# Node numbers as bytes for the transposed one-hots of a graph network kernel

**Profile.** One profiled execution on the slowest core, in us unless ns is written; L12 is line 12 of the kernel. 1 busy time (PEld: TensorE's weight loads), 2 busy tenths in 40 slices (PEclk: granted clock), 3 DMA queues, 4 the chain that ended last, 5 costly groups with the idle time before them and its releaser, 6 DMA issues. The chain is left out here.

```text
span 18275.4 us, 254484 instructions
## 1 busy us (share of the span) xinstructions
PE 8835.1 (48%) x56921; PEld 6925.0 (38%) x56922; DVE 10749.0 (59%) x22252; ACT 1715.8 (9%) x4211; POOL 10107.0 (55%) x10273
## 2 busy tenths in 40 slices
PE   0005202445444444444454456556466656664666
PEld 0005202444443444434444445555323632461246
DVE  8897003555554555545555566666645764676467
ACT  0000000000000000000000011111132023103310
POOL 0777753777746777737777547777302710460055
PEclk9999995555555555555555566666555865685577
DMA  0000003444433434334433433333488749845984
GB/s 7 1 1 1 1 24 76 105 104 105 104 70 99 104 105 105 103 65 105 104 104 104 81 91 99 99 99 99 94 220 231 228 101 220 245 156 136 220 252 124
DMA packets 1622828, 2006.95 MB, mean 110 GB/s; under 512 B 424249, under 2 KB 1153267, under 8 KB 1622248
## 3 DMA queue, kind: packets, MB, share of 16 engines
q0 software_dynamic: 427520, 861.25, 19.9%
q1 hardware_dynamic: 970140, 732.93, 12.9%
q10 hardware_dynamic: 224784, 409.31, 9.5%
HBM read 1441.41 MB, written 443.43 MB: 103 GB/s over the span
## 5 line engine op out<-in xcount | busy, mean ns | idle before, releaser
L1429 POOL DMA_INDIRECT arena<-gat_table,idx_stage x5280 | 5200.4, 985 | 2380.8 <-issue 1647.2
L2132 POOL DMA_INDIRECT arena<-edge_rows,idx_stage x1488 | 1488.2, 1000 | 3635.7 <-ACT idx_stage L2120 3191.1
L1357 PE MATMUL ps_sum<-arena 128*128 128x100 f32 x14080 | 3066.5, 407 | 502.5 <-DVE arena L1737 414.3
L1357 PEld LDWEIGHTS ps_sum<-arena 128*128 128x128 f32 x14080 | 2904.1, 314 | 570.9 <-issue 570.9
L1352 DVE TENSOR_TENSOR acc<-acc,ps_sum 128x100 f32 x7040 | 1808.4, 257 | 1435.6 <-issue 465.8
L2050 PE MATMUL ps_rows<-arena 128*128 x5280 | 1750.2, 420 | 1195.6 <-issue 841.9
L1313 POOL DMA_INDIRECT arena<-kv_table,idx_stage x1760 | 1757.7, 999 | 763.7 <-issue 563.2
L1544 PE MATMUL ps_dst<-arena 128*128 x5280 | 758.0, 189 | 2621.0 <-DVE arena L1343 2405.4
L633 POOL DMA_INDIRECT edge_pairs<-pair_stage,place_stage x1664 | 1599.2, 961 | 719.3 <-issue 506.2
L2014 DVE CAST acc<-ps_rows 128x1152 bf16<-128x1152 f32 x660 | 896.1, 1358 | 1447.7 <-PE ps_rows L2050 1447.7
L1544 PEld LDWEIGHTS ps_dst<-arena 128*128 128x128 bf16 x5280 | 549.4, 104 | 2939.6 <-issue 2787.5
(11 more groups left out here) (299 smaller groups left out, 9897.1 us busy)
## 6 DMA issues: line engine op xcount, KB each, us to landing
edge_rows<-acc SPq DMA_DIRECT2D x660, 592.0 KB, 5.4
arena<-arena SPq DMA_DIRECT2D x660, 400.0 KB
dloc_rows<-dloc_row_dram ACTq DMA_DIRECT2D x889, 256.0 KB
acc<-dloc_row_dram ACTq DMA_DIRECT2D x672, 256.0 KB
arena<-gat_table,idx_stage POOLq DMA_INDIRECT x5280
arena<-kv_table,idx_stage POOLq DMA_INDIRECT x1760
edge_pairs<-pair_stage,place_stage POOLq DMA_INDIRECT x1664, 2.1
arena<-edge_rows,idx_stage POOLq DMA_INDIRECT x1488
```

Of the source, the lines that this page charges most:

```text
L1357: last = nc.tensor.matmul(ps_sum[:, k // 4, (k % 4) * P:(k % 4) * P + width], onehot[:, r, k, :], rows[:, r, k, 0:width], start=True, stop ...
L1429: nc.gpsimd.indirect_dma_start(out=g.gat_ring[:, r, k, :], out_offset=None, in_=g.gat_table[:, :], in_offset=bass.IndirectOffsetOnAxis(ap= ...
L2132: nc.gpsimd.indirect_dma_start(out=bf16_ring[:, r, k].rearrange("p s w -> p (s w)"), out_offset=None, in_=g.edge_rows[:, :], in_offset=bas ...
```

**Timings so far.**

| what | value |
|---|---|
| time, median of 3 | 18257.27 us (18254.73 to 18262.56) |
| profiled execution: time, span | 18277.13 us, 18275.4 us |
| busy: DVE | 10749.0 us (59%) |
| busy: GpSimd (POOL) | 10107.0 us (55%) |
| busy: TensorE (PE), weight loads (PEld) | 8835.1 us (48%), 6925.0 us (38%) |
| busy: ScalarE (ACT) | 1715.8 us (9%) |
| DMA queue of ScalarE, q10 in the page's part 3 | 224784 packets, 409.31 MB, 9.5% of 16 engines |

**Task.**

```python
x = x + _L0_gnn_ref(h, edge_index, ...)   # 3 GAT layers: alpha_s[src] + alpha_d[dst], softmax by dst, weighted sum
x = x + _L1_gnn_ref(h, ...)               # attention by edge: q[rows]*k[cols], exp, weighted sum of v
x = x + _L2_gnn_ref(h, ...)               # 2 x (plain segment sum of h_nb[edge_src], linear, / std)
x = x + _L3_gnn_ref(h, ...)               # plain segment mean of x[src] @ W + b
# with h = relu(layernorm(x)) ahead of each
agg = jax.ops.segment_sum(h_nb[edge_src], edge_dst, num_segments=n)
```

**Patch.** The DRAM copy of the node numbers and the two SBUF buffers they are broadcast into become unsigned bytes in place of bf16. The plan limits the values to 128 before it writes them as bytes. The two compares that build the transposed one-hots read bytes; their outputs keep their types (bf16 in GAT and `expand_rows`, f32 in attention).

```diff
-    g.dloc_row_dram = nc.dram_tensor("dloc_row_dram", (2, TP * P), BF16)
+    g.dloc_row_dram = nc.dram_tensor("dloc_row_dram", (2, TP * P), U8)
...
-        dloc_tb = sb("dloc_tb", [P, TB, P], BF16)
+        dloc_tb = sb("dloc_tb", [P, TB, P], U8)
...
-                done(nc.vector.tensor_copy(dloc_tb[:], dloc_t[:]))
+                done(nc.vector.tensor_scalar(out=dloc_tb[:], in0=dloc_t[:], scalar1=float(P), scalar2=None,
+                                             op0=ALU.min))
...
-    g.dloc_rows = sb("dloc_rows", [P, 2, GROUP * P], BF16)
+    g.dloc_rows = sb("dloc_rows", [P, 2, GROUP * P], U8)
...
-    g.spread_ids = g.acc_flat[:, build:build + STAGES * GROUP * P // 2].bitcast(BF16)\
+    g.spread_ids = g.acc_flat[:, build:build + STAGES * GROUP * P // 4].bitcast(U8)\
         .rearrange("p (r e) -> p r e", r=STAGES)
```

More of the change, by code:

```diff
@@ L87 @@
 U16 = mybir.dt.uint16
+U8 = mybir.dt.uint8
 ALU = mybir.AluOpType
```

**Forecast.** The prediction took GpSimd's gathers to set the pace in GAT and attention, and DVE nowhere among the passes with the compare. From 18257 us it subtracted about 10 us net for less disturbed gathers: 18247 us, range 18170 to 18310.

**Effect.** Change in run time: +0.68%.

The kernel takes 18380.48 us (18379.75 to 18383.81, 4 runs) against 18256.0 us before (18253.07 to 18262.56, 4 runs): slower by 124 us, a ratio of 1.0068 with a 95% interval of 1.0051 to 1.0085. The profiled execution took 18380.82 us, its span is 18379.1 us. The profiled execution of the kernel before took 18277.13 us, 21 us above the median of its runs, so the two traces are only 103.7 us apart.

What follows compares the result with a forecast made beforehand.

Steps and rivals of the forecast that it cites:

- GpSimd sets the pace in GAT and attention: Gathers and the issue time between them make 10.4 us a group in GAT, 10.5 in attention, almost the whole pass.
- The gathers change by about -10 us: GpSimd's 7,040 gathers: a slower compare outside its fast rate may disturb them less, for about 10 us net gain.
- The compare costs 1214 ns: DVE's one-hot compare loses its fast rate with byte input: 1214 ns, adding 469 us in GAT, 102 attention, 489 expand_rows.
- DVE has room: DVE's longer compares fit its idle time: 469 of 1720 us in GAT, 0.74 of 2.2 us per expand_rows group.
- The rival named: In expand_rows, longer compares delay TensorE or the PSUM copy, adding 489 us: 18745 us; slower by over 0.2% given 0.17.
- The smaller transfer brings nothing: Bytes halve what the broadcast moves, but compares wait for it only 9.8 and 3.6 us in all, so about no gain.

**Why the prediction was wrong.**

The kernel got slower by 124 us because the byte compare that DVE runs in each GAT group, 765 ns long where the bf16 one took 504, holds up GpSimd's gathers, which set the pace in GAT: they went from a mean of 985 to 1009 ns, 5280 times, and between the two traces GAT grew by 121.1 us. With the bytes and a compare cut to half its columns (508 ns) the kernel took 18242.21 us; with bf16 numbers and a compare made to take 802 ns, 18416.74 us.

- *GpSimd sets the pace in GAT and attention.* This held, and more strictly than it was used: the busy time of the gathers in GAT grew by 126.7 us and the idle time before them fell by 5.2 us (2380.8 to 2375.6), together 121.5 us, which is the growth of GAT.
- *The gathers change by about -10 us.* This step failed, in size and sign: +126.7 us in GAT, nothing in attention. The prediction priced 10 ns a gather at 70 us and then took the longer compare to disturb the gathers less, since it would leave its fast rate; no row stood behind the 10 us that remained. The compare did get slower, but not as far as assumed: at 765 ns it still holds up the gathers, and for longer. A compare about as slow as assumed can indeed leave the gathers alone: one of 1.27 us, which also sums its output, cost the gathers that meet it 0 us in place of 14. That kernel took 18280.56 us, 1.0011 of the kernel before (1.0002 to 1.0021), so even then there was no gain.
- *The compare costs 1214 ns.* Missed. It took 745 to 765 ns with a bf16 output, and 755 as before with the f32 output of attention. The better price stood in the rows read: the compare from bf16 to f32, with one of its two tensors not 16 bits wide, took 754 ns before. DVE gained 172 us in GAT, 177 in `expand_rows` and none in attention, where 1,060 us had been expected in all.
- *DVE has room.* This held. In `expand_rows` its wait for TensorE fell from 1447.7 to 1251.7 us and the pass did not grow; in GAT an instruction of 0.36 us added behind the bf16 compare left the time at 18274.96 us, a ratio of 1.0008 (0.9998 to 1.0017). The rival named, 489 us of longer compares in `expand_rows`, did not occur.
- *The smaller transfer brings nothing.* Nearly: bytes with the GAT compare cut to half its columns ran at 0.9988 (0.9979 to 0.9998) of the kernel before, about 20 us less, and the stretch of `expand_rows` is 16 us shorter in the trace. That gain is small but real: each of its three passes lasts 863 to 866 us in the three traces with bf16 numbers and 857 to 862 us in the four with bytes. What in it got faster was not isolated.

How the compare reaches the gathers: a compare that starts 0.15 us after a gather and takes 0.48 us leaves it at 0.94 us; one of 0.74 us makes it 1.01, one of 0.78 us 1.05. A byte compare in the form that also sums its output takes 1.27 us and stretches none of them: what the stretched gathers that meet a compare and no message build take beyond 0.94 us was 14 us in all before, 71 us after, and 0 us in that form, with the kernel at 18280.56 us. So it is not that DVE is busy, but how it works; whether its slower rate or its form spares the gathers was not separated. The Trainium skill, SBUF — State Buffer, section "Who interferes with whom", says that a `tensor_scalar` in a two-port mode holds a pair of ports that DVE and GpSimd share, and that the form that writes out its accumulator does not; the traces agree, with those 71 and 0 us. The hold-up goes both ways in the trace after: the 62 compares that start 0.5 to 0.6 us into a gather take 0.89 us on average, the 203 that start 0.1 to 0.2 us into one 0.74 us, while in the trace with the summing form that compare takes 1.26 to 1.28 us wherever it starts. The Trainium skill, VectorE: DVE Perf Modes, section "What auto-detection actually checks", asks for 16-bit tensors throughout with step 1 for four elements a clock, and for two only for one source and the destination in SBUF, with outer sizes that are even or equal; the traces agree: 477 ns in bf16, 745 with a byte input, 802 in bf16 with every second element.

The other part is indirect. DVE's message build, a product of two SBUF tiles in each GAT group, stretches a gather that starts while it runs (1.14 us in place of 0.95), and the longer compare puts it later against the gathers, which start every 1.25 us: what the stretched gathers that overlap it take beyond 0.94 us rose from 179 to 262 us. In some 110 of these gathers of either trace, with 92 and 121 us of the loss, a scan of DVE overlaps too; the shares were not separated. Moved on to the next gather by 1.07 us of added DVE work the loss was 149 us, and the kernel fell to 18320.33 us. But moved by 0.28 us behind the short bf16 compare the loss was only 197 us. So the message build adds to the loss when the compare is long, but a shift of nearly the same size costs 83 us in one case and 18 in the other. GAT handles its groups in chunks of ten, and by the place in the chunk of the group whose rows are being gathered the two shifts agree in seven places (the loss grows by 64 us and by 70 us) and differ in the third to fifth, where the 95 us before become 114 us with the byte compare and 44 us with the short one. Why these three differ was not settled.

**What to carry to other kernels.**

Where GpSimd's gathers set the pace, price each DVE instruction twice: by its own time, and by what it does to the gathers while it runs; DVE's idle time does not pay for the second. Narrowing an operand to bytes can make a DVE instruction slower (here a compare went from 477 to 745 ns) without ending the disturbance; look for a row of the same operation with one operand that is not 16 bits wide to price it. A longer instruction in a form that leaves the gathers alone (here a compare of 1.27 us, the kernel at 18280.56 us) can beat a shorter one that does not (0.765 us, 18380.48 us).

**What the runs showed of the hardware.**

- Only a part of a gather's 0.94 us is open to a compare: one that ended 0.63 us into the gather cost nothing, one that ended 0.89 us into it cost 0.07 us, one that ended 0.93 us into it 0.11 us.
- The time of the compare in its forms, for 1,024 elements a partition and a bf16 output: 477 to 504 ns in bf16, 745 to 765 with a byte input, 802 in bf16 with every second element, 1272 with the sum of the output.
- 710 us more work on DVE made the kernel with bytes faster by about 60 us (18380.48 to 18320.33 us), by where it put another instruction against the gathers.
